# State-space layer and graph mixture of experts: small products of TensorE reordered against the totals of their steps

**Profiler page.** One profiled execution on the slowest core, in us unless ns is written; L12 is line 12 of the kernel. 1 busy time (PEld: TensorE's weight loads), 2 busy tenths in 40 slices (PEclk: granted clock), 3 DMA queues, 4 the chain that ended last, 5 costly groups with the idle time before them and its releaser, 6 DMA issues. The chain is left out here.

```text
span 6418.4 us, 62072 instructions
## 1 busy us (share of the span) xinstructions
PE 5406.3 (84%) x16436; PEld 2207.4 (34%) x16436; DVE 5004.5 (78%) x5285; ACT 3183.9 (50%) x5160; POOL 4500.9 (70%) x1746
## 2 busy tenths in 40 slices
PE   6888898888888888879888749998789977869897
PEld 2222232222222222223222214443657634424343
DVE  4988888988888988888898869998776643320788
ACT  5767677676776766767767732222001122222222
POOL 5999999999999999999999950000678777746000
PEclk8787888877878888888888869999689998989998
DMA  4444444444444444534444443110210122222498
GB/s 94 106 100 116 96 109 108 101 108 101 109 107 105 107 106 96 119 92 110 107 104 105 101 144 134 48 55 33 57 46 22 35 50 44 54 54 53 150 358 289
DMA packets 298325, 647.10 MB, mean 101 GB/s; under 512 B 123010, under 2 KB 137858, under 8 KB 292258
## 3 DMA queue, kind: packets, MB, share of 16 engines
q1 hardware_dynamic: 244034, 535.14, 32.7%
q10 hardware_dynamic: 20448, 76.56, 3.1%
q0 software_dynamic: 33536, 32.32, 2.6%
HBM read 240.27 MB, written 135.07 MB: 58 GB/s over the span
## 5 line engine op out<-in xcount | busy, mean ns | idle before, releaser
L858 DVE TENSOR_TENSOR_SCAN hb<-da,carry,hb 128x512 f32<-128x512 f32 x2048 | 2486.4, 1265 | 345.0 <-ACT da L1115 329.3
L770 POOL TENSOR_TENSOR hb<-delta_du_by_state,b_by_state 128x2048 f32<-128x2048 f32 x512 | 2310.7, 4532 | 176.2 <-PE psy L983 99.1
L1115 ACT ACTIVATE da<-delta_du_by_state,a_by_state 128x512 f32<-128x512 f32 x2048 | 1369.6, 683 | 488.1 <-DVE hb L858 420.0
L775 POOL TENSOR_TENSOR hb<-hb,c_by_state 128x2048 f32<-128x2048 f32 x256 | 1156.8, 4519 | 145.3 <-ACT carry L1129 145.0
L983 PE MATMUL psy<-hb,fold 128*32 128x512 f32 x4096 | 687.3, 750 | 555.7 <-POOL hb L775 420.7
L1185 POOL DMA_INDIRECT src_rows<-node_src,s_idx x512 | 551.4, 1077 | 856.9 <-DMA s_idx<-edge_src_sorted 701.1
L1241 ACT ACTIVATE e_hid<-e_up,b 128x512 f32<-128x512 f32 x512 | 350.6, 687 | 1529.5 <-PE e_up L1223 1525.1
L1223 PE MATMUL e_up<-e_xn,w 128*128 128x512 f32 x2048 | 1005.6, 617 | 57.9 <-DMA e_xn<-x_normed 39.9
L1232 PE MATMUL e_down<-e_hid,w 128*128 128x512 f32 x2048 | 967.8, 597 | 39.5 <-ACT e_hid L1241 39.5
L961 PE MATMUL psg<-xn,w_in 128*128 128x512 f32 x1024 | 589.6, 723 | 26.5 <-ACT delta_du L1079 23.8
L1223 PEld LDWEIGHTS e_up<-e_xn,w 128*128 128x128 f32 x2048 | 400.1, 200 | 523.4 <-issue 520.5
(11 more groups left out here) (325 smaller groups left out, 5964.9 us busy)
## 6 DMA issues: line engine op xcount, KB each, us to landing
delta_du_by_state<-delta_du SPq DMA_DIRECT2D x2048, 128.0 KB, 2.4
early_expert_outputs<-e_y ACTq DMA_DIRECT2D x104, 512.0 KB, 2.6
y_in<-early_expert_outputs SPq DMA_DIRECT2D x26, 2048.0 KB, 18.4
b_by_state<-b_c_rows SPq DMA_DIRECT2D x128, 256.0 KB, 5.1
y_gates<-gates SPq DMA_DIRECT2D x32, 1024.0 KB, 13.5
x_in<-in_x SPq DMA_DIRECT2D x32, 512.0 KB, 3.7
c_by_state<-b_c_rows SPq DMA_DIRECT2D x128, 128.0 KB, 5.6
x<-in_x SPq DMA_DIRECT2D x32, 512.0 KB, 3.6
```

The lines of the kernel that those rows point to most:

```text
L770: g.tensor_tensor(hb[s % 4][:, :, :], rep[d % 2][:, :, 1, :], bt[par][:, gr:gr + 1, :].to_broadcast([P, QB, T]), ALU.mult).then_inc(dbu_ma ...
L775: g.tensor_tensor(hb[s % 4][:, :, :], hb[s % 4][:, :, :], ct[par][:, gr // 2:gr // 2 + 1, :].to_broadcast([P, QB, T]), ALU.mult).then_inc( ...
L858: v.tensor_tensor_scan(hb[s % 4][:, q, :], da[DA_OF[e]][:, :], hb[s % 4][:, q, :], carry[:, QB * d + q, gr:gr + 1], ALU.mult, ALU.add).the ...
L1115: f(da[DA_OF[e]][:, :], rep[d % 2][:, q, 0, :], ACT.Exp, scale=a_rep[:, QB * d + q, gr:gr + 1]).then_inc(da_made, 1)
```

**Starting point.**

| | before |
|---|---|
| median of 3 runs (lowest to highest) | 6423.61 us (6415.1 to 6424.43) |
| the profiled execution's own time, its span | 6420.18 us, 6418.4 us |
| busy: TensorE, VectorE, ScalarE, GpSimd | 84%, 78%, 50%, 70% |
| VectorE's scans, L858 | 2048 of 1265 ns, 2486.4 us |
| GpSimd's multiplies by B, L770 | 512 of 4532 ns, 2310.7 us |
| GpSimd's multiplies by C, L775 | 256 of 4519 ns, 1156.8 us |
| ScalarE's decays, L1115 | 2048 of 683 ns, 1369.6 us |
| TensorE's totals, L983 | 4096 of 750 ns, 687.3 us |

**Reference program.**

```python
xz = einsum('bld,ed->ble', xs, in_proj_w);  u, res = split(xz, 2)
u = silu(causal_conv4(u) + conv_b)
dt, Bm, Cm = split(einsum('bld,ed->ble', u, x_proj_w), [16, 32])
delta = softplus(einsum('blr,dr->bld', dt, dt_proj_w) + dt_proj_b)
# for each token: 512 channels x 16 states
state = exp(delta * A) * state + delta * Bm * u
y = (state * Cm).sum(states) + u * D
out = einsum('ble,de->bld', y * silu(res), out_proj_w)
```

**Modification.** On TensorE dt3 moves from step 11 to step 10, res1 from step 13 to step 12, the delta sum of block 2 from step 11 to step 10, and that of block 3 from step 12 to step 11. All of these come ahead of the total of their step. On VectorE du2 moves from the middle of step 13 to the end of step 12. On ScalarE x2_1, u_out0 and u_out1 (copies out of PSUM) move one quarter later, and copy2 and copy3 move one quarter earlier. The number and size of the operations stay as they are.

```diff
-            ("dbc", 7, 2), ("dt0", 8, 0), ("h", 8, 1), ("dt1", 8, 2), ("dt2", 9, 1), ("dt3", 11, 0), ("res0", 12, 2),
-            ("res1", 13, 1), ("res2", 14, 0), ("res3", 14, 2)]
+            ("dbc", 7, 2), ("dt0", 8, 0), ("h", 8, 1), ("dt1", 8, 2), ("dt2", 9, 1), ("dt3", 10, 0), ("res0", 12, 2),
+            ("res1", 12, 1), ("res2", 14, 0), ("res3", 14, 2)]
...
-PE_SUM = {9: 0, 10: 1, 11: 2, 12: 3}
-
-VEC_MID = {"centre": 1, "centre2": 5, "du0": 11, "du1": 12, "du2": 13, "du3": 14}
-VEC_END = {"norm": 2, "norm2": 8}
-
-ACT_AT = {"square": (2, 1), "rstd": (2, 3), "x2_0": (3, 3), "x2_1": (4, 2), "u_out0": (4, 3), "u_out1": (5, 0), "u_out2": (5, 3), "u_out3": (6, 1),
+PE_SUM = {9: (0,), 10: (1, 2), 11: (3,)}
+
+VEC_MID = {"centre": 1, "centre2": 5, "du0": 11, "du1": 12, "du3": 14}
+VEC_END = {"norm": 2, "norm2": 8, "du2": 12}
+
+ACT_AT = {"square": (2, 1), "rstd": (2, 3), "x2_0": (3, 3), "x2_1": (4, 3), "u_out0": (5, 0), "u_out1": (5, 1), "u_out2": (5, 3), "u_out3": (6, 1),
...
-          "h_out": (10, 3), "soft1": (11, 0), "soft2": (12, 0), "copy0": (12, 1), "soft3": (12, 3), "copy1": (13, 0), "copy2": (13, 3),
-          "res_silu01": (14, 2), "copy3": (15, 0), "res_silu23": (2, 0)}
+          "h_out": (10, 3), "soft1": (11, 0), "soft2": (12, 0), "copy0": (12, 1), "soft3": (12, 3), "copy1": (13, 0), "copy2": (13, 2),
+          "res_silu01": (14, 2), "copy3": (14, 3), "res_silu23": (2, 0)}
...
-                        if s in PE_SUM and b.pre:
-                            delta_sum(b, PE_SUM[s])
+                        if b.pre:
+                            for d in PE_SUM.get(s, ()):
+                                delta_sum(b, d)
```

**Outcome.** New time over old: 0.9844, so faster.

The changed kernel takes 6321.22 us (median of 4 runs, 6315.58 to 6325.9) against 6422.11 us before, a ratio of 0.9844 with a 95% interval of 0.983 to 0.9857: 101 us or 1.6% faster. The forecast was 6325 us in a range of 6275 to 6390.

What follows compares the result with a forecast made beforehand. Neither VectorE nor GpSimd was taken as a pure bound; the order on slower helpers, above all TensorE's sequence, opens gaps. Per chunk 3.3 plus 1 less 1 us, times 31, about 100 us saved: 6325 us, range 6275 to 6390.

Steps and rivals of the forecast that it cites:

- the wait at dt3: ScalarE's wait before soft3 for dt3, queued behind step 10's totals and the third delta sum: 5.52 us, 155.7 over 31 chunks.
- the gap behind the fourth dt product (dt3): VectorE's scan idling for decays that ScalarE makes late after waiting for dt3; counted at 3.3 us a chunk.
- the second residual product and the earlier copies: VectorE's further gain from the second residual product and copies coming earlier; counted at 1 us a chunk.
- took 1 us off: Deduction per chunk for GpSimd's slack of only about 8 us and copies of output and u moving one decay later.
- dt3 issuing right after the copy that frees its bank: On TensorE, dt3 ahead of the totals can issue near 2017 and end near 2019; copy0 ends at 2016.97.
- nearly all of ScalarE's wait go: ScalarE's wait for dt3, averaging 5.0 us in 31 chunks, nearly all goes once dt3 precedes the totals.
- The danger that was named: Step 10's totals, if 2 us later than about 2021, delay GpSimd's second multiply 1 us a chunk: 6455 us; slower 0.07.

**Why the prediction was right, and where its sum was not.**

**The main cause.** The kernel became 101 us faster because TensorE, which takes its products in program order, no longer holds small products that ScalarE needs behind totals that wait for GpSimd and VectorE. ScalarE stood before such products and then made its decays late, and VectorE's scans waited for these: 329.3 us before, 160.7 after. VectorE's waits in the stage fell by 98 us in all, its work did not change, and a chunk takes 111.1 us instead of 114.4 in the mean. Moving only two products, dt3 and the second residual product, ahead of the totals gave a ratio of 0.9822 (0.9805 to 0.9838) to the kernel before, all of what the whole change gives (0.9844, 0.983 to 0.9857).

The Trainium skill's page "TensorE: Matmul & The Clock Gate", in its section on architectural detail, says that TensorE's queue can pull weight loads ahead of matmuls in flight, and that the queues of ScalarE and VectorE are strictly in order. The trace agrees on the strict order: ScalarE stood 5.52 us before one product while VectorE idled 3.88 us for the decays behind it. On TensorE no product overtook the waiting total in the chunk read.

**The size.** The forecast took 3.3 us a chunk over 31 chunks, about 100 us; 3.3 us and 101 us were measured, and the forecast time of 6325 us stood beside 6321.

**TensorE's clock.** The gain does not come from it: over 240 us of the stage the granted clock was 0.84 before and 0.83 after. But the forecast took the wait at dt3 for a matter of order alone. In both kernels the products there ran at the lower level (0.50), after TensorE had stood idle for 4.04 us before and 3.55 us after, and took 2.07 us where the same product took 1.12 us at the upper level. With the lengths of the upper level, 1.13 us for the delta sum from 2078.10 and 1.12 for dt3 behind it, dt3 would have ended at about 2080.3 in the chunk read of the kernel after, an estimate, and ScalarE came to it at 2080.52; as it was, ScalarE waited 1.77 us.

**The split was mis-sized.** The forecast's sum gave 3.3 us a chunk to the gap behind the fourth dt product (dt3), 1 us to the second residual product and the earlier copies, and took 1 us off. By this dt3 alone should have brought some 100 us. With dt3 moved alone the kernel took 6375.31 us, 50 us less, or 1.6 us a chunk. ScalarE's wait for dt3 did fall, from 162.4 to 31.7 us, but its wait for residual products rose from 64.0 to 129.2, for the engines now came earlier to the next product behind a total. The residual product was worth 60 us on top of dt3 and 36 us in the whole change, 1.2 to 1.9 us a chunk, where 1 us had been given to it together with the copies. Both terms were read from gaps in the trace before, while the second gap depends on whether the first is there: in that trace the wait for the residual product was long only in every other chunk of those read (3.45 and 0.87 us), and with dt3 moved it was about 4 us in each. That the total came out is partly luck: the term of dt3 was twice what dt3 brings alone, that of the residual product was too small, and 1 us was taken off for reasons that do not show. The granted clock, 0.868 to 0.873 with dt3 alone against 0.858 to 0.862 before, may have a share in the 50 us; no run separates it.

**dt3's own place was not the point.** The forecast had the gain come from dt3 issuing right after the copy that frees its bank. In the chunks read it issued 4.71 us after the end of that copy before the change and 0.96 us after it with the change, and it ended 3.03 us after it, where the forecast had some 2 us. The forecast also had nearly all of ScalarE's wait go; over the run 57.1 of 162.4 us stayed. But with dt3 (and the delta sum of block 3, which needs it) left in place and all else moved, ScalarE still waited 100 us for it over the run, and the kernel took 6319.9 us, no more than with it. What stands between that copy and dt3 before the change is a total and a delta sum. With only that sum taken away and the residual product moved, the kernel took 6321.8 us, a ratio of 0.9847 (0.983 to 0.9863), all of the gain. With dt3 moved in place of the sum it took 18 us less on the same chip (6303.96 us), so the two ways are not quite equal.

**What was taken off.** One us a chunk was taken off for GpSimd's small slack and for the copies of output and u that move later. Neither reason shows as such. With these copies put back the kernel took 6320.84 us: VectorE's wait for mean2, the mean of the second norm, fell by 39 us and that for decays rose by 33. With GpSimd's multiplies by C halved, 17 us of its work a chunk less, it took 6313.97 us, a ratio of 0.9838 (0.9822 to 0.9855).

The Trainium skill's page "Perfetto Trace Analysis", in "Identifying the Most-Contended Engine", takes the engine of highest occupancy for the one to make faster first. After the change that is GpSimd, busy for 230.33 us of 240 in this stage, and for the kernel after the measurement says otherwise: of 555 us of saved work 537 became waits of GpSimd for totals and for the last states of the scans (`carry`).

**What may give part back.** The delta sum of block 3 now stands ahead of a total and waits for the softplus; VectorE's gate, the multiply by silu(res), waits for that total, 27.4 us over the run instead of 2.1. With this sum put back the gate's wait went, but the scans' wait for GpSimd's multiply rose from 10.3 to 34.9 us, and the kernel took 6315.2 us, a ratio of 0.9834 (0.982 to 0.9847): not separable from the change. With GpSimd's multiplies by C halved, and the sum and dt3 in their places of before, it took 6279.51 us, a ratio of 0.9793 (0.977 to 0.9816). That the two limits hide each other is the reading that fits, and it is argued from the waits and not shown: this last kernel differs in dt3 too, and its runs go with TensorE's granted clock, from 6260.66 us at 0.869 to 6297.31 us at 0.859. At 0.859 the halved multiplies with the change as it is took 6313.07 us, so 16 us of the difference stand at the same clock.

**The danger that was named did not come.** The forecast priced a total that ends too late for GpSimd's next multiply at 6455 us. In the chunk read it ends 0.4 us before that multiply starts, where the forecast had some 1 us to spare, and GpSimd's waits for totals over the run were 99.1 us before and 102.2 after.

**Open.** The residual product was never moved alone. It carries 36 us of the whole change and 60 us on top of dt3, so it could be that it brings most of the gain by itself, and what dt3 or the sum brings on top of it is not measured. Moving only dt3 and the residual product came out at 6303.96 us, 0.22% better than the whole change by the ratios, but the two intervals overlap. Which of the other moves costs this, if it is real, was not found; putting back the copies or the last sum singly did not bring it. Of the kernels on that one chip, the one with the sum of block 2 ahead and dt3 behind the total was the slower by 18 us, which points to the places of that sum and of dt3.

**What to carry to other kernels.**

Where an engine works in program order, look for small items with a consumer waiting that stand behind an item which itself waits for a slow producer, and count what lies between the moment at which their inputs are ready and their issue. Such waits along one ring of engines need not add up: removing one can make the next longer (here the wait for residual products went from 64.0 to 129.2 us when only dt3 was moved), so price a change of several by removing all of them in thought and asking which wait ends last then. An engine that is busy for 96% of a stage may still have its work taken away for nothing, as GpSimd after this change; its occupancy says that it is near the limit, not that it is the limit.

**What was not expected of the hardware.**

Lengths came out as the trace before showed them: multiplies of 128x2048 on GpSimd took 4.5 us and halved ones of 128x1024 took 2.35, and scans took 1.26 us before and after. What the forecast had not priced is TensorE's clock, which the trace before already had at its lower level (0.50) behind 4.04 us of idle time.
